# Moving the normalisation of the next batch to the end of a batch's step, in chunks

### What is the reference?

```python
# layer 1: adapter, x = x + up(relu(down(x))) with weights made for the batch
# layer 2: layer norm, then weight, bias and a bias of the condition
mean = jnp.mean(input, axis=-1, keepdims=True)
var = jnp.mean(jnp.square(input - mean), axis=-1, keepdims=True)
out = (input - mean) * jax.lax.rsqrt(var + EPS) * weight + bias
out = (out + tar_bias) * weight + bias
# layer 3: RMS norm with gamma and beta, 16 heads of attention, gated feed-forward layer
x = x + a_alpha * _attention(_ada_rmsnorm(x, t, attn_gamma_w, attn_beta_w), W_q, W_k, W_v, W_o)
x = x + f_alpha * _swiglu(_ada_rmsnorm(x, t, ffn_gamma_w, ffn_beta_w), gate_w, hidden_w, out_w, out_b)
```

### Which lines change?

In the six middle steps the square roots of the norms, with their reciprocals and broadcasts, move from slots 27, 30, 41 and 44 to slots 64, 65, 73 and 74; the second square moves from slot 35 to 69, its sum from 37 to 70, the rounding to a high part from 50 to 76. Scaling on VectorE is split into four chunks of 128x512 that also take the factor in, two a slot; the bias is added on ScalarE, for k = 0 in place and for k = 1 inside the rounding to f16, and the low part is made in chunks too. The store of the finished input of the next batch moves behind all weight loads of the step. Steps 0 and 7 keep their schedule.

```diff
@@ -1011,10 +1011,10 @@
 KROWS = 3 * DH + 2 * HG
 PREP_STEPS = 10
 MEAN_STEP = 1 + C
-PREP_AT = [4, 7, 9, 11, 13, 18, 27, 30, 41, 44]
-SUM_AT = [14, 23, 37]
-SQUARE_AT = [21, 35]
-HIGH_AT = 50
+PREP_AT = [4, 7, 9, 11, 13, 18, 64, 65, 73, 74]
+SUM_AT = [14, 23, 70]
+SQUARE_AT = [21, 69]
+HIGH_AT = 76
 ALONE_PREP_AT = [None] * (MEAN_STEP + 1) + [3, 6, 16, 19]
 ALONE_SUM_AT = [None, None, 12]
 ALONE_SQUARE_AT = [None, 9]
@@ -1240,6 +1240,9 @@
         a_hi_done = sem("a_hi_done")
         a_done = sem("a_done")
         first_hi = sem("first_hi")
+        piece_done = sem("piece_done")
+        late_hi = sem("late_hi")
+        late_lo = sem("late_lo")
         first_lo = sem("first_lo")
         x3_stored = sem("x3_stored")
         xr_in = sem("xr_in")
@@ -1436,9 +1439,8 @@
                         load(b, i, units[i])
                         if i == 6:
                             load_residual(b)
-                        if i == 14 and not last:
-                            store_residual(b + 1)
                     if not last:
+                        store_residual(b + 1)
                         for c in range(C):
                             store_out(b - 1, c)
 
@@ -1764,6 +1766,16 @@
                     act.wait_ge(a_part, C * n)
                     nc.scalar.activation(a_hi[:], sq[:], ACT.Copy).then_inc(a_hi_done, 1)
 
+                def add_bias(n, c):
+                    act.wait_ge(piece_done, 2 * C * (n - 2) + c + 1)
+                    nc.scalar.activation(xa[:, c, :], xa[:, c, :], ACT.Identity,
+                                         bias=t["tar"][:, c, bass.ds(n, 1)]).then_inc(x3_part, 1)
+
+                def a_high_chunk(n, c):
+                    act.wait_ge(piece_done, 2 * C * (n - 2) + C + c + 1)
+                    nc.scalar.activation(a_hi[:, c, :], sq[:, c, :], ACT.Identity,
+                                         bias=t["cn"][:, CN_AB, c, bass.ds(n, 1)]).then_inc(late_hi, 1)
+
                 def first_high(c):
                     nc.scalar.activation(a_hi[:, c, :], sq[:, c, :], ACT.Identity,
                                          bias=t["cn"][:, CN_AB, c, 0:1]).then_inc(first_hi, 1)
@@ -1894,8 +1906,14 @@
                                 squares(b, b + 1, square_at(b).index(slot))
                             if slot in (at[MEAN_STEP + 1], at[MEAN_STEP + 3]):
                                 root(b, (at.index(slot) - MEAN_STEP) // 2)
-                            if slot == high_at(b):
+                            if b == 0 and slot == high_at(b):
                                 a_high(b + 1)
+                            elif b > 0 and slot in (at[7], at[7] + 1):
+                                for c in (2 * (slot - at[7]), 2 * (slot - at[7]) + 1):
+                                    add_bias(b + 1, c)
+                            elif b > 0 and slot in (high_at(b), high_at(b) + 1):
+                                for c in (2 * (slot - high_at(b)), 2 * (slot - high_at(b)) + 1):
+                                    a_high_chunk(b + 1, c)
                         for gp in range(GROUPS - 1):
                             if slot == turn_slot(gp) - 1:
                                 o_high(b, gp, last)
@@ -1984,6 +2002,29 @@
                             .then_inc(x3_part if k == 0 else a_part, 1)
                     if k == 0:
                         dve.wait_ge(x3_part, C * n)
+
+                def scale_chunk(b, n, k, c):
+
+                    key = ("prep", MEAN_STEP + 2 + 2 * k)
+                    ps = wait_filled(dve, b, key)
+                    weight = t["w2"][:, c:c + 1] if k == 0 else t["cn"][:, CN_AG, c, bass.ds(n, 1)]
+                    if k == 1:
+                        dve.wait_ge(x3_part, C * n)
+                    op = nc.vector.scalar_tensor_tensor(out=(xa, sq)[k][:, c, :], in0=xa[:, c, :], scalar=weight, in1=ps,
+                                                        op0=ALU.mult, op1=ALU.mult)
+                    op.then_inc(piece_done, 1)
+                    if c == C - 1:
+                        dve.wait_ge(piece_done, 2 * C * (n - 2) + C * k + C)
+                        dve.sem_inc(is_emptied(b, key), 1)
+
+                def a_low_chunk(n, c):
+                    dve.wait_ge(late_hi, C * (n - 2) + c + 1)
+                    nc.vector.scalar_tensor_tensor(out=a_lo[:, c, :], in0=sq[:, c, :],
+                                                   scalar=t["cn"][:, CN_AB, c, bass.ds(n, 1)], in1=a_hi[:, c, :],
+                                                   op0=ALU.add, op1=ALU.subtract).then_inc(late_lo, 1)
+                    if c == C - 1:
+                        dve.wait_ge(late_lo, C * (n - 2) + C)
+                        dve.sem_inc(a_done, 1)
 
                 def a_low(n):
                     dve.wait_ge(a_hi_done, n)
@@ -2189,12 +2230,20 @@
                                 centre(b)
                             if slot in (at[MEAN_STEP + 1], at[MEAN_STEP + 3]):
                                 inverse(b, (at.index(slot) - MEAN_STEP) // 2)
-                            if slot in (at[MEAN_STEP + 2], at[MEAN_STEP + 4]):
-                                k = (at.index(slot) - MEAN_STEP) // 2 - 1
-                                scale_by_inverse(b, k)
-                                condition(b, b + 1, k)
-                            if slot == high_at(b) + 1:
+                            for k in range(2):
+                                first = at[MEAN_STEP + 2 + 2 * k]
+                                if b == 0 and slot == first:
+                                    scale_by_inverse(b, k)
+                                    condition(b, b + 1, k)
+                                elif b > 0 and slot in (first, first + 1):
+                                    for c in (2 * (slot - first), 2 * (slot - first) + 1):
+                                        scale_chunk(b, b + 1, k, c)
+                            if b == 0 and slot == high_at(b) + 1:
                                 a_low(b + 1)
+                            elif b > 0 and slot in (high_at(b) + 1, high_at(b) + 2):
+                                first = high_at(b) + 1
+                                for c in (2 * (slot - first), 2 * (slot - first) + 1):
+                                    a_low_chunk(b + 1, c)
                         for h in range(NH - 1):
                             if slot == weigh_slot(h) + 1:
                                 normalise(b, h)
```

### Where does the old version spend its time?

The page is one execution under the profiler, slowest core; times in us unless marked ns, Lnnn a source line. Parts: engine busy times, 40 slices in busy tenths (PEclk is TensorE's granted clock), DMA queues, the critical chain, the costliest instruction groups (busy, mean ns, idle before and its releaser), DMA issues. The chain is left out here.

```text
span 2889.8 us, 44073 instructions
## 1 busy us (share of the span) xinstructions
PE 2728.4 (94%) x17908; PEld 1340.2 (46%) x17938; DVE 1760.7 (61%) x2448; ACT 1338.4 (46%) x1813; POOL 828.3 (29%) x453
## 2 busy tenths in 40 slices
PE   8999999999998878999989989999999999999999
PEld 4444454444444334445445444444444544544544
DVE  5778778778776574663664565466467366466332
ACT  4333333333332384365366267357446536636521
POOL 0400000000001162354165056046236415605511
PEclk9999999999998878999999999999999999999999
DMA  5544444344774503324422621622432352261232
GB/s 205 182 150 165 145 145 159 124 168 161 227 247 119 153 1 95 110 68 123 137 69 88 168 74 67 175 73 80 132 118 74 109 147 68 72 168 66 67 117 88
DMA packets 181578, 354.23 MB, mean 123 GB/s; under 512 B 46592, under 2 KB 104064, under 8 KB 175104
## 3 DMA queue, kind: packets, MB, share of 16 engines
q1 hardware_dynamic: 181376, 351.41, 38.2%
HBM read 280.05 MB, written 54.53 MB: 116 GB/s over the span
## 5 line engine op out<-in xcount | busy, mean ns | idle before, releaser
L1610 PE MATMUL ps_f<-f_hi,ring 128*128 128x512 f16 x2048 | 661.9, 380 | 9.1 <-DVE f_lo L2094 9.1
L1503 POOL TENSOR_TENSOR split_p<-prob,split_p 128x1024 f16<-128x1024 f32 x256 | 544.6, 2130 | 362.1 <-ACT split_p L1800 361.8
L2010 DVE TENSOR_REDUCE q_max<-ps_s 128x1 f32<-128x512 f32 x490 | 333.6, 685 | 132.9 <-PE ps_s L1618 132.0
L543 PE MATMUL ps_u<-h_hi,up_hi 128*128 128x512 f16 x1024 | 390.3, 381 | 11.1 <-DVE h_lo L768 11.0
L1791 ACT ACTIVATE prob<-ps_t 128x512 f32<-128x512 f32 x491 | 287.8, 592 | 230.1 <-PE ps_t L1634 203.4
L544 PE MATMUL ps_u<-h_lo,up_hi 128*128 128x512 f16 x1024 | 390.5, 381 | 0.0
L545 PE MATMUL ps_u<-h_hi,up_lo 128*128 128x512 f16 x1024 | 390.1, 381 | 0.0
L1610 PE MATMUL ps_f<-f_lo,ring 128*128 128x512 f16 x1024 | 388.7, 380 | 0.0
L1488 POOL TENSOR_TENSOR g_lo<-g,g_hi 128x512 f16<-128x512 f32 x128 | 165.4, 1292 | 705.3 <-ACT g_hi L1828 705.3
L1610 PEld LDWEIGHTS ps_f<-f_hi,ring 128*128 128x128 f16 x2048 | 199.3, 98 | 253.9 <-DVE f_lo L2094 13.5
L1610 PE MATMUL ps_f<-g_hi,ring 128*128 128x512 f16 x1024 | 314.3, 379 | 0.0
(11 more groups left out here) (282 smaller groups left out, 4443.3 us busy)
## 6 DMA issues: line engine op xcount, KB each, us to landing
ring<-in_hyper SPq DMA_DIRECT2D x128, 512.0 KB, 4.2
ring<-split_gh SPq DMA_DIRECT2D x128, 512.0 KB, 3.3
ring<-split_attn SPq DMA_DIRECT2D x64, 512.0 KB, 4.2
ring<-split_out SPq DMA_DIRECT2D x64, 512.0 KB, 3.8
qs<-split_p SPq DMA_DIRECT2D x96, 128.0 KB, 4.5
ks<-split_p SPq DMA_DIRECT2D x96, 128.0 KB, 4.6
x_next<-in_x SPq DMA_DIRECT2D x8, 1024.0 KB, 6.9
ring<-in_up SPq DMA_DIRECT2D x16, 512.0 KB, 4.6
```

What stands on the lines that cost most here:

```text
L543: nc.tensor.matmul(bank, hi, h0_hi[:, c, :], start=(c == 0), stop=False)
L1503: nc.gpsimd.tensor_tensor(p_lo[:, h % 2, two, :], prob[:, two, :], p_hi[:, h % 2, two, :], ALU.subtract).then_inc(p_lo_done, 1)
L1610: mm = nc.tensor.matmul(ps_f[:, bank, :], lo if term == 2 else hi, r_lo if term == 1 else r_hi, start=(q == 0), stop=(q == count - 1))
L2010: nc.vector.tensor_reduce(q_max[:, gp % 2, qb, r:r + 1], ps, AX.X, ALU.max)\
```

### What were the times without the change?

| what | value |
|---|---|
| profiled execution, its time / its span | 2891.64 us / 2889.8 us |
| mean granted clock of TensorE, share of full speed | 0.977 |
| busy, share of the span: TensorE, VectorE, ScalarE, GpSimd | 94%, 61%, 46%, 29% |
| score to score on TensorE, slots 35 to 36 (starts 1233.59, 1235.32 us) | 1.73 us |
| VectorE, row maximum of a score tile (L2010), mean | 685 ns |
| VectorE, scaling by the inverse, 128x2048 (L1972) | 2272 to 2289 ns |
| VectorE, factor and bias, 128x512 (L1983), mean | 542 ns |
| VectorE, an operation with a scalar and a PSUM operand, 128x512 (L2120), mean | 689 ns |
| ScalarE, exponential of a tile (L1791), mean | 592 ns |
| ScalarE, high part of two tiles of probabilities, 128x1024 (L1800), mean | 1057 ns |
| ScalarE, rows of negative maxima (L1782) | 1.86 us |
| GpSimd, low part of two tiles of probabilities, 128x1024 (L1503), mean | 2130 ns |
| GpSimd, a sum of 128x1024 f32 in layer 0 (L409) | 2367 ns |
| GpSimd, a difference of 128x512 (L1488), mean | 1292 ns |
| TensorE, the broadcast of the inverses, 8 matmuls (L1546) | 1.05 us |

### What was expected?

The prediction took TensorE to bound the steps, every stretch of its standing still being lost: 2888 - 38 us of old waits + 31 us of new ones = 2881 us, range 2856 to 2905.

### Did it help?

The edit cost 0.64% of the run time.

The changed kernel takes 2907.93 us (median of four runs, 2905.01 to 2908.74) against 2888.73 us for the kernel before, measured beside it. The ratio is 1.0064, with a 95% interval of 1.0050 to 1.0078: the change makes the kernel slower by about 19 us. Its profiled execution has a span of 2906.3 us, 16.5 us more than the one of before, and a mean granted clock of 0.972, where it was 0.977.

What follows compares the result with a forecast made beforehand.

Steps and rivals of the forecast that it cites:

- The old waits come back: Middle steps: moving the next batch's prep out of the scores returns some 38 of 42.6 us of TensorE waits.
- The new waits: Slots 64 to 77: first broadcast about 1.7 us, second column sum 3 to 4, second root 0.5; 30 to 36 us in all.
- The clock: Middle steps: no clock term; waits counted at their length, 7.1 us a step before, 5 to 6 after.
- The way to the other side: By the second norm, ScalarE and GpSimd lag; TensorE waits 9 us a step, 54 against 38, giving 2904 us; slower 0.27.
- Off the path: VectorE's saved time and the moved store are off the path, with no term in the sum.

### Why was the prediction wrong?

The prediction was 2881 us, faster, as 2888 less 38 us of old waits of TensorE plus 31 us of new ones. The kernel takes 2908 us.

**The main cause of the outcome.** In each of the six middle steps TensorE now waits 3.6 us for GpSimd's sum over the chunks of the second squares, and behind each of these waits it runs 6.83 us at half its clock. With the wait filled by 14 matmuls whose result nobody uses the half clock was gone and the kernel took 2894.1 us, 14 us less, with 18 us more work on TensorE. With GpSimd's second sum left out (the second norm is then computed from a quarter of the features) it took 2873.7 us, 34 us less, of which 16 us are idle time and 17 us busy time. Why the sum is late was seen in the trace: it stands in GpSimd's list behind a low part of probabilities of 2.14 us, which itself waits for ScalarE, and takes 2.34 and 1.26 us, while TensorE needs it three short slots later.

**The old waits come back: 38 us. Nearly right.** TensorE's waits of 14.5, 10.4 and 3.9 us for scaling and root are gone. Of the 13.8 us of the rows for the negative maxima only 7.5 went: the later of its two waits in a step stayed (1.06 us in the first middle step, before and after), so it did not come from the moved work, to which the prediction had put it down. That makes 36.3 us, with 1.4 us of another small wait 37.7.

**The new waits: 31 us. Right for the late slots, but not all of them.** The first broadcast of inverses waits 1.5 us a step (said: 1.7), the column sum for GpSimd's second sum 3.6 us (said: 3 to 4), the second root nothing (said: 0.5): 30.6 us. Two more were not foreseen, 0.65 us a step each, and stand early in the step, where work was taken away: in the first middle step the weighted sum waits for its low part at 1215.36 us, ahead of which a column sum had kept TensorE busy for 0.95 us before, and a score waits for a turned tile at 1250.02 us. In all the new ones are about 39 us. Old and new waits cancel, 60.8 against 61.7 us, and by waits alone the kernel would have been within 1 us of before: the forecast gain of 7 us was not there even in the waits.

**The clock: no term. This step failed.** The prediction put every wait down at its own length, the old at 7.1 us a step and the new at 5 to 6, as if only their sum counted. It does not: the old waits were several, spread over some 40 us of a step, the longest 2.4 us, and there were three spells of 3.41 us at the half level in six steps; of the new ones one is 3.6 us long, and each step has a spell twice as long. TensorE's busy time grew by 16.0 us with the same matmuls, nearly the whole of the 16.9 us by which the seven steps behind the first grew. The row was there to be read: in the kernel before, the matmuls of 512 columns behind the 2.4 us wait of the first middle step start 0.43 us apart (1259.58, 1260.00):

```profile
1258.77 0.58 PE L1659 MATMUL ps_s<-ident,on_lo 128*128 128x128 f16 x4 [2.41 <-DVE x_next L1972]
...
1259.58 0.63 PE L1610 MATMUL ps_f<-f_hi,ring 128*128 128x512 f16 x1
1260.00 0.63 PE L1610 MATMUL ps_f<-f_lo,ring 128*128 128x512 f16 x1
```

**The way to the other side.** As the strongest way to a slower kernel the prediction named a backlog of ScalarE and GpSimd that costs 9 us of new waits a step, with 2904 us. The time came out near that, but by luck: the new waits are 6.4 us a step (38.6 us), and the rest is the clock. ScalarE can be full (19.5 of 20 us with GpSimd's second sum left out) while TensorE is busy 19.1 us of the same 20. GpSimd's queue was half of the story, the clock the other half. That GpSimd's sums are long is no surprise by the Trainium skill, "GPSIMD Engine Reference", section "3.1 Elementwise — side-by-side cycle accounting", where an f32 tensor_tensor takes 1.96 times as long there as on VectorE. The trace agrees: 2.34 us for 128x1024 on GpSimd, 2.27 to 2.29 us for twice as many elements on VectorE (the scaling before the change, which reads one operand from PSUM).

**Off the path.** The prediction took VectorE's saved work and the moved store to bring nothing. With the new operations in the old slots the kernel took 2905.4 us, no gain; but there a bank also comes free later, so the saved work alone was not measured. What the store's place brings was not tried alone either; no wait of TensorE in the middle steps names it in any trace.

What stays open: with the gap filled the kernel is still 4.5 us above the kernel before (2894.1 against 2889.5), though it has no half clock left in these steps. Its idle time and filling together are 69.4 us, where the idle time was 64.9. TensorE's own matmuls are busy about 1548.2 us in it, and 1548.3 us with the sum left out; before, it was 1549.4 us, of which about 5.1 us are the half clock's, an estimate (half of 10.2 us, as the matmuls start twice as far apart there). Some 4 us of busy time that come with the late slots are thus not explained. Nor is it shown why only two of the six old waits of 2.4 us had a spell at the half level behind them.

Not tried was the sum ahead of the low part in GpSimd's list. The squares were ready at 1308.39 us, GpSimd stood idle for the 1.77 us up to 1310.09, and the two sums take about 3.7 us; by these rows, an estimate, they would end near 1312.1 us, and TensorE asks for them at 1312.37. What the low part would cost by coming later is open.

### What carries over to other kernels?

Don't add up TensorE's waits as if a microsecond of one were worth a microsecond of another: list them by length, look in the timeline at how far apart the matmuls start behind each, and price a long one with its tail; here a wait of 3.6 us cost about another 2.9 us each time (17.1 us of busy time over six, against the kernel without the sum and without half clock). When work moves to slots with more room, the room has to be on every engine of the chain, in its place in that engine's list: here ScalarE was the fuller one by share, and GpSimd's 3.6 us between two low parts were what arrived late. Moving the consumer four slots back (2905.2 us) only showed the next consumer of the same queue; leaving the sum out of the queue gave 34 us, at the price of the result.

### What did the runs show of the hardware?

- Equal standing still, unequal clock: 64.9 us of idle time in the stretch went with 10.2 us at half clock, 65.8 us with 41.0, and 70.7 us with 27.3, where the longest wait was 2.9 us (the new operations in the old slots). The sum of the waits does not tell the half clock.
- Matmuls that do nothing useful, put in place of a wait, made the kernel 14 us faster (2907.9 to 2894.1 us), and its middle steps had no half clock left.
- Behind waits of 2.0, 0.2 and 0.8 us close together the half clock came as well (the second root and broadcast four slots later), though not in every step: five spells in six steps.
- Waits of 2.4 us alike in six steps had a spell of 3.41 us behind them in two and none in four (the kernel before).
